# Transition from the first stage to the layers: four steps of the last block's norm at other places in ScalarE's list

### Which function is being tuned?

```python
x = L0_attn_x
x = x + _layernorm(_L0_attn_ref(_layernorm(x), Wv, Wo, Wg, Wb))          # first stage: gives x1
x = x + _layernorm(_L0_ffn_ref(_layernorm(x), Wqkv, ...))                # six layers, fed by the normalised x1
# ... two more residual layers

def attn_layer(x, Wqkv, qs, ksc, Wo):                                    # in each of the six layers
    q, k, v = jnp.split(x @ Wqkv, 3, -1)
    q = l2norm(q) * qs
    k = l2norm(k) * ksc                                                  # then rotary tables
    out = local_attention(q, k, v)                                       # window 32, softmax
    return out @ Wo
```

### What does the change do?

In ScalarE's list two groups of steps stand later. (1) `write_x1` of block 7, `seeds` of norm 15 and `spread` of block 6 stood behind block 1's squared seeds (`seed_square(1)`); they now stand behind the first half of block 1's value copy, `copy_v(1, 0)`, which is the next step of the list. (2) `write_xn` of block 7 stood behind the first exponentials of block 0 (`exps(0, 0)`); it now stands behind the fourth square of block 2, `square(2, 3)`. Between these two places stand only `square(2, 2)` and `square(2, 3)`. No instruction is added or removed, and the lists of the other engines are the same.

```diff
--- before.py
+++ after.py
@@ -1517,7 +1517,7 @@
                 if 4 * s + c >= 2:
                     act.wait_ge(sq_summed, 4 * s + c - 1)
                 act.activation(sq[:, c % 2, :], PQ[c % 2][:, :], ACT.Square).then_inc(squared, 1)
-                if (s, c) in ((0, 2), (1, 1)):
+                if (s, c) in ((0, 2), (1, 1), (2, 3)):
                     rest_of_first("squared block %d" % s)
 
             def copy_v(s, a):
@@ -1528,8 +1528,8 @@
                 if s >= 3:
                     act.wait_ge(pv_mm, 2 * s - 4)
                 act.copy(V[:, s % NV, 8 * a:8 * a + 8, :], PQ[a][:, :].rearrange("p (h d) -> p h d", d=DH)).then_inc(v_copied, 1)
-                if (s, a) == (0, 1):
-                    rest_of_first("copied values of block 0")
+                if (s, a) in ((0, 1), (1, 0)):
+                    rest_of_first("copied values of block %d" % s)
 
             def copy_q(s, h):
 
@@ -1581,8 +1581,6 @@
                 c = norm_columns(s)
                 act.wait_ge(seeded, 3 * norms_to(s) - 1)
                 act.activation(seed2[:, c], seed[:, c], ACT.Square).then_inc(seeded, 1)
-                if s == 1:
-                    rest_of_first("seeded block 1")
 
             def x_high(n):
 
@@ -1611,8 +1609,6 @@
                 x = Sm[:, s % 2, 4 * h:4 * h + 4].rearrange("p c u k -> p (c u k)")
                 act.wait_ge(sm_shifted if h else ps_shifted, s + 1)
                 act.activation(x, x, ACT.Exp).then_inc(exped, 1)
-                if (s, h) == (0, 0):
-                    rest_of_first("exponentials of block 0")
 
             def copy_p(s, h):
 
@@ -1692,11 +1688,11 @@
                     first.write_xn(act, NJ - 2)
                 elif where == "squared block 1":
                     first.seeds(act, 2 * NJ - 2)
-                elif where == "seeded block 1":
+                elif where == "copied values of block 1":
                     first.write_x1(act, NJ - 1)
                     first.seeds(act, 2 * NJ - 1)
                     first.spread(act, NJ - 2)
-                elif where == "exponentials of block 0":
+                elif where == "squared block 2":
                     first.write_xn(act, NJ - 1)
                 elif where == "copied P of block 0":
                     first.spread(act, NJ - 1)
```

### Where does the old version spend its time?

The page is one execution under the profiler, slowest core; times in us unless marked ns, Lnnn a source line. Parts: engine busy times, 40 slices in busy tenths (PEclk is TensorE's granted clock), DMA queues, the critical chain, the costliest instruction groups (busy, mean ns, idle before and its releaser), DMA issues. The chain is left out here.

```text
span 1053.0 us, 34348 instructions; the slowest of 8 cores (1047.4 to 1053.0 us)
## 1 busy us (share of the span) xinstructions
PE 858.1 (81%) x13247; PEld 728.4 (69%) x13247; DVE 906.8 (86%) x2292; ACT 757.9 (72%) x1631; POOL 828.4 (79%) x819
## 2 busy tenths in 40 slices
PE   2233124699899999999999999999999899867696
PEld 2133013488788878788878888778888788755596
DVE  8997998799899998899988999889999899646534
ACT  4245233688789978788978988788888799755343
POOL 3985769799999998899999999889999899610010
PEclk9557555899999999999999999999999999988799
DMA  3002100061012122021222112211211121104000
GB/s 83 0 1 71 40 8 21 21 175 41 29 58 63 54 71 76 15 62 58 77 67 63 50 27 71 77 52 58 73 50 46 56 68 37 43 1 110 1 1 11
DMA packets 43005, 52.24 MB, mean 50 GB/s; under 512 B 5918, under 2 KB 29276, under 8 KB 42716
## 3 DMA queue, kind: packets, MB, share of 16 engines
q1 hardware_dynamic: 42844, 50.04, 16.3%
HBM read 24.07 MB, written 0.79 MB: 24 GB/s over the span
## 5 line engine op out<-in xcount | busy, mean ns | idle before, releaser
L1189 POOL TENSOR_TENSOR b_qk<-b_qk,b_m 128x512 f32<-128x512 f32 x192 | 245.8, 1286 | 6.9 <-DVE b_m L1804 6.8
L1198 POOL TENSOR_TENSOR b_qk<-b_qk,b_rn 128x512 f32<-128x512 f32 x192 | 199.4, 1050 | 2.6 <-DVE b_rn L1851 2.6
L1813 DVE TENSOR_REDUCE b_ss<-b_sq 128x8 f32<-128x512 f32 x192 | 128.2, 678 | 9.1 <-ACT b_sq L1519 8.4
L1626 ACT COPY b_PTz<-Z 64x512 f32<-64x512 f32 x192 | 111.3, 580 | 23.9 <-PE Z L1368 22.2
L1338 PE MATMUL Z<-zero_ident,b_qk 128*128 128x128 f32 x768 | 116.5, 280 | 2.6 <-issue 1.4
L1338 PEld LDWEIGHTS Z<-zero_ident,b_qk 128*128 128x128 f32 x768 | 94.4, 144 | 25.1 <-issue 3.9
L1233 POOL TENSOR_TENSOR b_Sm<-b_Sm,b_rinv 128x512 f32<-128x512 f32 x96 | 100.6, 1048 | 7.7 <-DVE b_rinv L1908 7.5
L1386 PE MATMUL PV_PO<-b_PTz,b_VS 128*64 128x64 f32 x1536 | 96.9, 226 | 1.7 <-ACT b_PTz L1626 1.3
L1400 PEld LDWEIGHTS PV_PO<-b_OT,b_wo 128*128 128x128 f32 x768 | 93.1, 192 | 4.9 <-ACT b_OT L1639 1.2
L1400 PE MATMUL PV_PO<-b_OT,b_wo 128*128 128x128 f32 x768 | 93.6, 275 | 1.2 <-ACT b_OT L1639 1.1
L1386 PE MATMUL PV_PO<-b_PTz,b_V 128*64 128x64 f32 x1536 | 93.5, 222 | 0.0
(11 more groups left out here) (377 smaller groups left out, 2757.1 us busy)
## 6 DMA issues: line engine op xcount, KB each, us to landing
b_VS<-b_V SPq DMA_DIRECT2D x96, 192.0 KB, 2.6
raw<-in_L_ffn_Wqkv_dram SPq DMA_DIRECT2D x48, 192.0 KB, 2.8
b_VS<-b_V SPq DMA_DIRECT2D x96, 64.0 KB, 2.5
b_wo<-in_L_ffn_Wo_dram SPq DMA_DIRECT2D x24, 128.0 KB
b_w<-in_L_ffn_W_dram SPq DMA_DIRECT2D x12, 170.5 KB
a_X<-in_L_attn_x_dram SPq DMA_DIRECT2D x2, 512.0 KB, 4.1
b_rot<-in_rot_dram SPq DMA_DIRECT2D x1, 1024.0 KB, 5.0
raw<-in_L_ffn_W_dram SPq DMA_DIRECT2D x4, 256.0 KB, 3.0
```

Of the source, the lines that this page charges most:

```text
L1189: pool.tensor_tensor(x, x, m2[:, c % 2, :], ALU.add).then_inc(summed, 1)
L1198: pool.tensor_tensor(x, x, rn[:, s % 2, 8 * c:8 * c + 8].unsqueeze(2).broadcast_to([P, 8, DH]), ALU.mult)\
L1626: ins = act.copy(PTz[r, h, :, :, :, u, :].rearrange("p c i b t -> p (c i b) t"), PT[h][r, :].rearrange("p (c t) -> p c t", t=WIN))
L1813: dve.tensor_reduce(ss[:, 8 * c:8 * c + 8, 0], sq[:, c % 2, :].rearrange("p (h d) -> p h d", d=DH), AX.X, ALU.add)\
```

### What were the times without the change?

| what | value |
|---|---|
| median of 3 runs | 1058.6 us (1056.14 to 1064.15) |
| profiled execution, its own time | 1054.81 us |
| span of its slowest core | 1053.0 us (cores 1047.4 to 1053.0) |
| PE (TensorE matmul) busy | 858.1 us, 81% |
| DVE (VectorE) busy | 906.8 us, 86% |
| ACT (ScalarE) busy | 757.9 us, 72% |
| POOL (GpSimd) busy | 828.4 us, 79% |

### Faster or slower?

Change in run time: -0.42%.

The kernel takes 1053.34 us (median; before 1057.53 us on the same chip), ratio 0.9958 with a 95% interval of 0.9941 to 0.9974: 4.4 us less, by the interval 2.7 to 6.2 us. Timed a second time beside the kernel before, on another occasion, the ratio was 0.9973 (0.9961 to 0.9985): 2.9 us less. The forecast was 1056.0 us, 2.6 us less. The medians are over all runs, also those in which one die ran at a lower clock and some per cent longer; ratios and mean spans leave these out.

What follows compares the result with a forecast made beforehand. ScalarE's order was taken to bound the layers' start, a nearly full GpSimd what follows. Gains of 1.7 + 1.0 = 2.7 us, less some tenths, took 1058.6 - 2.6 to 1056.0 us, range 1052.0 to 1059.8.

Steps and rivals of the forecast that it cites:

- The place: Start of the layers, 189 to 206 us: no engine is full, and ScalarE's order holds the others.
- The first wait: ScalarE's wait for VectorE's norm before block 1's value copy: block 2's first square comes 1.7 us earlier, not 3.
- The second wait: ScalarE's wait before the last normalised rows, ahead of block 2's third square: VectorE's 1.04 us wait for that square goes.
- The sum: Both waits in the layers' start together: 1.7 + 1.0 = 2.7 us earlier for all that follows.
- The tenths that were to be lost later to GpSimd's full list: After the start, GpSimd nearly full: some tenths of a us of the 2.7 us gain are lost.
- The way to the other side: In the 26 us behind the start, TensorE's clock at 0.88 costs 2.0 us, gain swallowed: 1060.6 us; no separate chance given.

### Why was the prediction right?

The main cause is that two waits of ScalarE on the first stage's last norm no longer hold the start of the layers. With both gone VectorE reached the third chunk of the layers' block 2 3.1 us earlier (mean of 8 cores), and the mean span of the cores fell by 2.8 us on one occasion, with a standard error of 0.4 us. With only the first gone the mean span fell by 1.6 us, with only the second by 0.6 us.

- The place. The prediction said that no engine is full between 189 and 206 us, and that ScalarE's order holds the others. The same 17 us on one core after the change hold 15.40 us of VectorE's work instead of 12.94, and 13.81 of GpSimd's instead of 11.69. When 7.4 us of needless copies were put ahead of the freed value copy, the end came 6.3 to 6.7 us later than in the changed kernel: the place lies on the path that sets the end.
- The first wait, said to give 1.7 us and not the 3.2 us of TensorE's idle time, because the same norm still holds the three steps moved behind the value copy (x1's last rows, the last seeds, the spread of block 6). With 0.34 us taken off for the later start of this trace, TensorE did start block 2 3.3 us earlier (190.63 for 193.55), and ScalarE's first square of block 2 only 1.7 us earlier (193.16 for 194.51). With this half alone the mean span fell by 1.6 us (ratio 0.9985, interval 0.9972 to 0.9997). With the three steps moved one place further, behind that square, the square came another 1.5 us earlier, VectorE's 1.25 us wait behind it went too, and GpSimd's work at about 227 us came 1.4 us earlier still: the cap was where the prediction had it.
- The second wait, said to give 1.0 us, VectorE's wait for the third square of block 2, and not the 2.06 us that ScalarE idled. With both halves that wait is gone, and VectorE's product comes 2.8 us earlier on the core that the prediction read, which is 1.7 + 1.1. With this half alone the product came 0.9 us earlier (mean of 8 cores), GpSimd's work at about 227 us 0.9 us (some 1.5 us by an estimate that takes off TensorE's wait for the layers' first weights, 0.8 us there and 0.2 us before) and the mean span was 0.6 us shorter. By the times (ratio 1.000, 0.9985 to 1.0014) it can't be told from no change at the end, so the size of this half is known less well than that of the first.
- The sum, 2.7 us. GpSimd's work at about 227 us came 2.8 us earlier in one trace of the changed kernel and 2.0 us in another, as a mean of the cores. The mean spans of the timed runs give 2.8 us on one occasion and 3.1 us across two. The two comparisons of the slowest cores gave 4.4 us (2.7 to 6.2) and 2.9 us (1.6 to 4.1). The part of the 4.4 us beyond 2.8 was seen in no trace and did not come again; the runs don't show what it was, other than scatter between runs. The forecast time of 1056.0 us was 2.7 us above the measured 1053.34: it began at 1058.6 us, the median of three runs, where the kernel before then took 1057.53, and the rest is the larger gain of that occasion.
- The tenths that were to be lost later to GpSimd's full list. They were not shown. ScalarE's casts of x, one for every pair of blocks, are marks along the layers. In one trace of the changed kernel their gain goes from 2.9 us at 214 us to 2.4 us at 856, in the other from 2.4 to 0.9, but the mean spans of the timed runs keep 2.8 and 3.1 us. This size stays open within half a microsecond.
- The way to the other side, a lower TensorE clock between 206 and 232 us with the gain swallowed by a full engine, priced at 1060.6 us: it did not come. The granted clock there was 0.96 before and 0.99 and 0.97 in the two traces after, as means of the cores; on the core that the prediction read, 0.95 before and 1.00 and 0.93 after.
- Not foreseen: TensorE's wait did not vanish but moved. It now waits 2.09 us instead of 0.77 for the second half of the value copy, which stands behind the three moved steps. It costs nothing against before, since that copy also comes earlier (193.66 us for 195.22).
- Not foreseen either: what comes earlier in the start can meet a transfer. TensorE's first output projection of the layers waited for weights by 0.2 us before, and 0.2 and 1.1 us in the two traces of the changed kernel (means of the cores; 2.45 us on one core). That can account for the difference between the 2.8 and the 2.0 us above: by an estimate that takes the waits off, the two are 2.8 and 2.9 us.

Each engine's steps run here in the order of its list: a step without a wait of its own stood 3 us behind one that waited. By the Trainium skill, "PSUM — Partial Sum Buffer", section "Engine vs sequencer instructions", the queues of ScalarE, VectorE and GpSimd are strictly first in, first out; the traces agree, with the value copy at 192.82 us behind the waiting steps and at 189.81 us ahead of them.

### What carries over to other kernels?

When an engine's list mixes the end of one stage with the start of the next, look for a step that is ready but stands behind one that waits for another engine, and put it first. Price such a move by the next step that the waiting ones still hold, and by the wait of the engine that is fed, not by the idle time that the move removes: here idle times of 3.20 and 2.06 us were worth about 1.6 and about 1 us. For a gain of a quarter of a per cent, read a mark close behind the changed place and average it over the cores: two traces of the changed kernel agreed there (3.1 and 3.2 us), but 25 us further on they differed by 0.8 us, mostly because of a wait for a transfer. What reaches the end is better read from the mean span of the cores over many runs than from the slowest core.

### What was not expected of the hardware?

Cores of one run differ by more than the change: TensorE's granted clock between 189 and 206 us was 0.75, 0.79, 0.80, 0.80, 0.70, 0.80, 0.88 and 0.86 on the eight cores before, and some cores show a dip to 0.96 between 258 and 304 us, after a stretch at full clock with TensorE busy 25 of 26 us. Cores without the dip had been as busy (25.32 us for 25.06), so what sets it off is not shown. In the kernel with the second half alone a core with the dip took 31.1 us for a pair of blocks where one without it took 29.6 us, 1.5 us, half of what the whole change is worth. How late the layers' first weights land differs too: the changed kernel gave 0 to 0.6 us of waiting for them in one trace and 0 to 2.45 us in the other, though on the core with the 2.45 us the first of these transfers was issued at 206.8 us, and at 207.3 us in the trace where that core did not wait. Full clock is 2.4 GHz; a mean of 0.96 means that a small part of the stretch was granted the lower level, 1.2 GHz.
